# The query spread over the heads moved from GpSimd to ScalarE, with a third buffer

## What was changed

ScalarE writes `q_bd` itself: for each of the two groups and each of the four heads one activation reads `ps_qk` and writes that head's 16 columns of every block, with the head mask folded into a scale and a bias per channel. That is eight activations of 128 x 224 in place of two. GpSimd's two multiplications of 128 x 896 per band and `q_sb` are gone. `q_bd` has three buffers, taken by the band number modulo 3, where it had two. The mask is loaded earlier and the tables are made once by VectorE.

```diff
-        q_sb = sb("q_sb", [P, 2, G, BT])
-        q_bd = sb("q_bd", [P, 2, G, NT, HG, QQ])
+        q_bd = sb("q_bd", [P, 3, G, NT, HG, QQ])
+        own_scale = sb("own_scale", [P, HG])
+        own_bias = sb("own_bias", [P, G, HG])
...
 # TensorE, scores
-                            for count in due(q_spread, j.lin(G, G)):
-                                pe.wait_ge(q_spread, count)
+                            for count in due(q_kept, j.lin(1, 1)):
+                                pe.wait_ge(q_kept, count)
...
-                                    qs = q_bd[:, j.parity, g, 2 * pair + t].rearrange("p h q -> p (h q)")
+                                    qs = q_bd[:, j.c % 3, g, 2 * pair + t].rearrange("p h q -> p (h q)")
...
 # VectorE, once
+                dve.tensor_scalar(own_scale[:], own_sb[:], SCALE, None, ALU.mult).then_inc(mask_cast, 1)
+                dve.wait_ge(mask_cast, 2)
+                for g in range(G):
+                    dve.tensor_scalar(own_bias[:, g], own_sb[:], bq_sb[:, g:g + 1], None, ALU.mult).then_inc(mask_cast, 1)
...
 # ScalarE, k == 2
-                        for count in due(q_spread, j.lin(G, G)):
-                            act.wait_ge(q_spread, count)
-                        for g in range(G):
-                            mm = act.activation(q_sb[:, n2.parity, g], ps_qk[:, g], ACT.Identity, bias=bq_sb[:, g:g + 1], scale=SCALE)
+                        for count in due(scores_made, j.lin(BATS)):
+                            act.wait_ge(scores_made, count)
+                        for g in range(2):
+                            for hh in range(HG):
+                                mm = act.activation(q_bd[:, n2.c % 3, g, :, hh, :], ps_qk[:, g].rearrange("p (t q) -> p t q", t=NT),
+                                                    ACT.Identity, bias=own_bias[:, g, hh:hh + 1], scale=own_scale[:, hh:hh + 1])
                         mm.then_inc(q_kept, 1)
...
 # GpSimd
-                    if k in (1, 2) and n1.inside:
-                        g = k - 1
...
-                        pool.tensor_tensor(
-                            q_bd[:, n1.parity, g],
-                            q_sb[:, n1.parity, g].rearrange("p (t q) -> p t q", t=NT).unsqueeze(2).broadcast_to([P, NT, HG, QQ]),
-                            own_sb[:].unsqueeze(1).unsqueeze(3).broadcast_to([P, NT, HG, QQ]),
-                            ALU.mult).then_inc(q_spread, 1)
```

More of the change, by code:

```diff
@@ L306, in build @@
         q_kept = sem("q_kept", NBANDS)
-        q_spread = sem("q_spread", G * NBANDS)
         v_made = sem("v_made", NBANDS)
@@ L433, in load_tables @@
                 sp.dma_start(low_in[:], lower).then_inc(weights_loaded, 16)
-                sp.dma_start(own_sb[:], own).then_inc(weights_loaded, 16)
             n_vz = 16 * 4
@@ L475, in body @@
                     sp.dma_start(id_sb[:], ident).then_inc(projections_loaded, 16)
+                    sp.dma_start(own_sb[:], own).then_inc(projections_loaded, 16)
                     for dst, src in ((bq_sb, bq), (bk_sb, bk)):
@@ L537, in _ @@
                     sp.wait_ge(x1_stored[p], count)
-            for last_use in (scores_made, values_weighted, logits_kept, heads_low, ln2_turned_kept, q_spread, ranks_made, gate_steps, gate_exponentials, logits_made):
+            for last_use in (scores_made, values_weighted, logits_kept, heads_low, ln2_turned_kept, ranks_made, gate_steps, gate_exponentials, logits_made):
                 sp.wait_ge(last_use, totals[id(last_use)])
@@ L584, in _ @@
         def _(pe):
-            for count in due(projections_loaded, 16 * 8):
+            for count in due(projections_loaded, 16 * 9):
                 pe.wait_ge(projections_loaded, count)
@@ L622, in body @@
                         if j.c == 0 and k == 0:
-                            for count in due(weights_loaded, 16 * 12):
+                            for count in due(weights_loaded, 16 * 11):
                                 pe.wait_ge(weights_loaded, count)
                             pe.wait_ge(projection_weights_low, 5)
-                            pe.wait_ge(mask_cast, 3)
+                            pe.wait_ge(mask_cast, 6)
                         for count in due(exponentials_made, j.lin(BATS, k - 1)):
@@ L1043, in _ @@
             dve.wait_ge(gate_steps, GATE * NBANDS)
-            for used in (values_weighted, heads_high, q_kept, ln1_turned_high, ln2_turned_kept, q_spread, probabilities_made, k_kept, ranks_made, gate_exponentials, ln2_scale):
+            for used in (values_weighted, heads_high, q_kept, ln1_turned_high, ln2_turned_kept, probabilities_made, k_kept, ranks_made, gate_exponentials, ln2_scale):
                 dve.wait_ge(used, totals[id(used)])
@@ L1141, in _ @@
                 act.copy((wq, wk_, wv, wo)[n][0][:], w_raw[:, n]).then_inc(projection_weights_high, 1)
-            act.wait_ge(mask_cast, 1)
+            act.wait_ge(mask_cast, 4)
             def body(j):
@@ L1211, in _ @@
             run(act, body)
-            for used in (scores_made, values_weighted, logits_kept, heads_low, ln2_turned_kept, q_spread, ranks_made, gate_steps, logits_made):
+            for used in (scores_made, values_weighted, logits_kept, heads_low, ln2_turned_kept, ranks_made, gate_steps, logits_made):
                 act.wait_ge(used, totals[id(used)])
```

## The program it belongs to

```python
x = x + conv(ln_c(x), wq, bq, wk, bk, wv, bv, wo, bo)
# in conv:
q = x @ wq.T + bq;  k = x @ wk.T + bk;  v = x @ wv.T + bv
logits = einsum('ndhw,ndkhw->nkhw', q, unfold(k)) * HEAD_DIM ** -0.5   # per head, 49 neighbours
attn = softmax(logits, axis=1)
out = einsum('nkhw,ndkhw->ndhw', attn, unfold(v));  return out @ wo.T + bo
# then
t = t + ffn(ln_t(t), gate_w, gate_b, W1, b1, W2, b2)    # top 2 of 8 experts, gelu
```

## Baseline

| | before |
|---|---|
| time, median of 3 runs | 1793.94 us (1793.2 to 1798.0) |
| the profiled execution | 1795.6 us, span 1793.8 us, granted clock 0.977 |
| busy over the span: PE / DVE / ACT / POOL | 94% / 71% / 57% / 68% |
| chain that ended last, by engine | PE 71%, POOL 10%, issue 9%, DVE 6%, DMA 2% |
| chain, lines of this work | PE ps_qk L594 5%, POOL q_bd L1308 4%, POOL s_sb L1289 3% |

### One profiled run, no edit

One profiled execution on the slowest core, in us unless ns is written; L12 is line 12 of the kernel. 1 busy time (PEld: TensorE's weight loads), 2 busy tenths in 40 slices (PEclk: granted clock), 3 DMA queues, 4 the chain that ended last, 5 costly groups with the idle time before them and its releaser, 6 DMA issues.

```text
span 1793.8 us, 74789 instructions
## 1 busy us (share of the span) xinstructions
PE 1691.6 (94%) x28080; PEld 1514.2 (84%) x28080; DVE 1268.4 (71%) x4245; ACT 1014.1 (57%) x3494; POOL 1217.1 (68%) x1170
## 2 busy tenths in 40 slices
PE   5999999999999999999999973999999999999995
PEld 5788888888888888888888763999999999999994
DVE  4577767777776777777777758777777777777773
ACT  3555555555555555555555534666556666555663
POOL 2477777777777777777777764666666666666664
PEclk9999999999999999999999976999999999999998
DMA  4543344343434334343433325777777777777773
GB/s 119 167 120 114 107 113 126 106 121 103 114 106 131 107 106 121 104 121 113 116 106 110 103 77 204 171 176 171 169 171 169 171 174 174 172 169 171 169 174 59
DMA packets 178143, 241.89 MB, mean 135 GB/s; under 512 B 25644, under 2 KB 142908, under 8 KB 177516
## 3 DMA queue, kind: packets, MB, share of 16 engines
q1 hardware_dynamic: 136380, 181.74, 34.6%
q0 software_dynamic: 41408, 55.37, 18.1%
HBM read 155.19 MB, written 84.34 MB: 134 GB/s over the span
## 4 chain that ended last, share of the span: by engine, by line
PE 71%; POOL 10%; issue 9%; DVE 6%; DMA 2%; SPq 0%; ACT 0%; DVEq 0%; POOLq 0%; ACTq 0%
PE pf_h L775 17%; PE pf_y L802 16%; PE ps_s L642 8%; PE ps_qk L594 5%; PE ps_o L670 5%; PE ps_t L653 4%; POOL q_bd L1308 4%; PE ps_vy L747 3%; POOL s_sb L1289 3%; PE ps_vy L707 3%; PE ps_qk L601 3%; PE pf_x L788 2%; PE ps_vy L731 2%; DMA out<-f_y,f_id 2%; PE ps_s L629 2%
## 5 line engine op out<-in xcount | busy, mean ns | idle before, releaser
L1367 POOL DMA_INDIRECT out<-f_y,f_id x212 | 368.0, 1736 | 248.3 <-ACT f_y L1266 201.1
L1289 POOL TENSOR_TENSOR s_sb<-s_sb,rs 128x360 f32<-128x360 f32 x336 | 221.4, 659 | 221.3 <-DVE rs L1017 218.9
L1161 ACT ACTIVATE s_sb<-ps_s,mx 128x120 f32<-128x120 f32 x784 | 276.4, 362 | 87.2 <-DVE mx L1005 87.2
L1325 POOL DMA_INDIRECT slots<-xn,pos x224 | 220.2, 983 | 58.0 <-issue 53.5
L775 PE MATMUL pf_h<-f_xh,f_wh 128*128 128x256 f32 x848 | 250.5, 295 | 2.6 <-DVE f_wl L1094 2.6
L802 PE MATMUL pf_y<-w_hi,f_hh 128*128 x848 | 245.6, 290 | 1.5 <-DVE f_t L1129 1.5
L1094 DVE TENSOR_TENSOR f_wl<-f_w,f_wh 128x1024 fp32r<-128x1024 f32 x106 | 129.9, 1225 | 165.2 <-ACT f_wh L1235 165.2
L1266 ACT ACTIVATE f_y<-f_t,f_cw 128x256 f32<-128x256 f32 x212 | 96.5, 502 | 263.5 <-DVE f_t L1129 263.5
L642 PE MATMUL ps_s<-k_pad,q_bd 128*64 128x70 f32 (+2 forms) x5152 | 244.9, 235 | 0.0
L775 PE MATMUL pf_h<-f_xh,f_wl 128*128 128x256 f32 x848 | 240.5, 284 | 0.0
L775 PE MATMUL pf_h<-f_xl,f_wh 128*128 128x256 f32 x848 | 240.4, 284 | 0.0
(11 more groups left out here) (143 smaller groups left out, 4572.6 us busy)
## 6 DMA issues: line engine op xcount, KB each, us to landing
f_w<-in_W SPq DMA_DIRECT2D x106, 512.0 KB, 4.4
f_x<-slots SPq DMA_DIRECT2D x106, 272.0 KB, 2.8
v_win<-v_pad SPq DMA_DIRECT2D x488, 40.0 KB
v_win<-v_pad SPq DMA_DIRECT2D x244, 60.0 KB
x_in<-in_x SPq DMA_DIRECT2D x56, 224.0 KB, 3.4
v_pad<-v_sb SPq DMA_DIRECT2D x224, 56.0 KB
x_res<-in_x SPq DMA_DIRECT2D x56, 224.0 KB, 2.8
out<-x_sb SPq DMA_DIRECT2D x56, 224.0 KB, 3.2
```

The source lines that it names most:

```text
L1161: mm = act.activation(s_sb[:, kb, t, :], ps_s[kb % 2][:, t], ACT.Exp, bias=mx[:, kb, t:t + 1], accum_out=sm[:, kb, t:t + 1])
L1289: pool.tensor_tensor(s_sb[:, kb, 0:n, :], s_sb[:, kb, 0:n, :], rs[:, kb, 0:n].unsqueeze(2).broadcast_to([P, n, KK]), ALU.mult).then_inc(pr ...
L1325: pool.indirect_dma_start(slots, bass.IndirectOffsetOnAxis(ap=pos[0:HT, o.parity, 2 * h + i:2 * h + i + 1], axis=0), xn2[0:HT, o.parity, h ...
L1367: pool.indirect_dma_start(out, bass.IndirectOffsetOnAxis(ap=f_id[:, i.slot(4), h, :], axis=0), f_y[:, i.slot(4), h, :], None, compute_op=A ...
```

## Measured

Run time went up by 2.7%.

| | before | changed |
|---|---|---|
| time, median | 1793.57 us (4 runs, 1792.9 to 1798.0) | 1842.35 us (4 runs, 1840.2 to 1843.8) |
| ratio | | 1.0267, 95% interval 1.0251 to 1.0283 |
| span of the profiled execution | 1793.8 us | 1842.0 us |

A forecast was written before the change was run, and what follows sets the result against it. The prediction took TensorE to set the pace in attention and summed 1794 us before, plus 22 us of stall, minus 6 us of relief, to 1810 us, with a range of 1786 to 1832.

The forecast's parts named there:

- the direction: Whole kernel: the change was forecast to make it slower, chance 0.65, against 0.22 for faster and 0.13 for the same.
- the length of the burst: ScalarE's eight activations reading the queries, per band: 2.8 us if overlapping as the old pair did, 3.2 us at mean busy time.
- TensorE sets the pace in the attention stretch, so only its waits count: Attention stretch: TensorE busy 941 of 960 us, so work leaving GpSimd is worth only what TensorE waits for it.
- The slack of the key projection: Before TensorE's key projection overwrites the queries' tile, at 516.08: almost 1.9 us of slack per band before the change.
- From the burst to the stall: Burst begun at 513.42 ends at 516.2 to 516.6, key projection at 516.08: stall of 0.3 to 0.7 us per band.
- TensorE cannot make it up: Attention bands: TensorE has no idle time to recover the stall, so 56 x 0.4 = 22 us are lost.
- the copy of the keys absorbs the later exponentials: ScalarE's copy of the keys, idle 1.77 us before it, can absorb the later exponentials; nothing added.
- 6 us for the relief of GpSimd and VectorE: Attention stretch: 6 us gained from GpSimd's two dropped multiplications per band and VectorE's gain, where TensorE idles 19 us in all.
- a normalisation that ran for 1.77 us beside GpSimd's multiplication: VectorE, beside GpSimd's spread: a normalisation of 1.77 us gains too, mostly off the path, within the 6 us allowed.

## Review

### Why the prediction was wrong: the direction held, the stall was more than twice as long

The prediction was 1810 us, in a range of 1786 to 1832; the changed kernel took 1842.35 us, 48.8 us more than before, where 16 were forecast. The main cause: ScalarE's eight activations take 3.55 us in each band, and TensorE, which may overwrite the queries' PSUM tile with the keys only when the last one has read it, waits about 1.0 us per band for them. With six of the eight left out (from the fourth band on), and all the rest of the change kept, the kernel took 1784.31 us, where the kernel before took 1791.34 on the same chip: those six cost some 55 to 58 us, and the rest of the change gives some 7 us or a little more. The step that failed is the length of the burst, put at 2.8 to 3.2 us.

**TensorE sets the pace in the attention stretch, so only its waits count: right.** It was busy for 941 of 960 us of attention before, at the full granted clock. GpSimd lost 185 us of work and ScalarE gained 145 us, and neither sum can be found in the time; 51 us of a new wait on one line can. Moving TensorE's next scores ahead of the key projection, with ScalarE's work unchanged, brought 1842.35 down to 1804.50 us.

**The slack of the key projection: right.** The prediction read it from one band as the 2.66 us from the start of ScalarE's reading to TensorE's first matmul on the keys (513.42 to 516.08). With two activations of the new form in place of eight, so that TensorE has nothing to wait for, the distance is 512.96 - 510.30 = 2.66 us again. The burst started no earlier and no later in relation to TensorE.

**The length of the burst, 2.8 to 3.2 us: the step that failed.** It was carried over from the two activations that read the queries before, 0.456 us each and 0.79 us the pair. Those have a constant for the scale; the new ones read both scale and bias from table columns. They take 568 ns in the mean, and eight take 3.55 us. With a constant scale and nothing else changed, eight took 2.82 us and the kernel 1798.63 us: the lower of the prediction's two lengths, 2.8 us, holds for activations with a constant scale, as the old ones were, and the change reads the scale from a table. Writing adjacent elements in place of 14 pieces left the burst at 3.54 us and the time at 1843.94 us, so the writes are not it. The Trainium skill, in "ScalarE: Activation LUTs" under "What ACT_TABLE_LOAD costs", states that each [128,1] pointer operand adds about 93 ns to an activation; these runs agree, with (3.55 - 2.82) / 8 = 0.091 us.

**From the burst to the stall: right, had the burst been right.** The prediction put the burst's end against TensorE's first matmul on the keys, allowed a little for the semaphore, and so made 0.3 us of stall out of a burst of 2.8 us; with the constant scale the burst took 2.82 us and the weight load waited 0.32 us per band. The same working with 3.55 us gives 3.55 - 2.66 = 0.89 us, and about 1.05 us with that allowance; measured were 1.04 us per band. The allowance has to cover two things that the rows show: 0.05 us from the burst's end to TensorE's start, and 0.11 us by which the weight load, which waits as well, otherwise runs ahead of its matmul. In the band of before (start, duration):

```profile
515.97 0.28 PE L707 MATMUL ps_vy<-wv_hi,xnT_lo 128*112 128x256 f32 x1
515.97 0.30 PEld L594 LDWEIGHTS ps_qk<-xnT_hi,wk_hi 128*128 128x128 f32 x2
516.08 0.38 PE L594 MATMUL ps_qk<-xnT_hi,wk_hi 128*128 128x224 f32 x2
```

Between the kernel with two activations and the changed one a band differs by 19.01 - 17.99 = 1.02 us. In 56 bands it is some 57 us, where the prediction had 56 x 0.4 = 22. With 57 in place of 22, and the 6 us that it allowed for the relief, its sum is 1845 us, against 1842.35.

**TensorE cannot make it up, and the copy of the keys absorbs the later exponentials: right.** The wait ahead of that copy went from 1.77 us to 0.62 us and stayed positive, and no wait of TensorE for the copy or the exponentials appeared in the changed kernel. VectorE does wait for ScalarE's next copy behind the burst, 51.0 us in all (80 to 1020 us) where it waited for none before; TensorE's wait for what VectorE makes of it stayed at 6.6 us, against 6.7.

**6 us for the relief of GpSimd and VectorE: right in sign, somewhat too small.** With two activations per band the kernel is 0.42% faster than before (interval 0.27 to 0.56%), some 7 us, and its first three bands still stall, by about 1 us each. With the constant scale it is 7.3 us slower than before, while the remaining wait of 0.32 us makes 18 us in 56 bands. Both come to about 10 us, an estimate. By one profiled execution of each kernel it is more, 18.26 - 17.99 = 0.27 us per band, or 15 us; single executions of the kernel before differ by up to 9 us, so the size stays open.

The prediction named a normalisation that ran for 1.77 us beside GpSimd's multiplication, mostly off the path. Half of the instructions of that row did so, and its mean fell from 1087 to 410 ns (the kernel before, then two activations per band, 80 to 1020 us):

```profile
L866 DVE TENSOR_SCALAR xn<-x_sb,mv,rs 112x256 f32<-112x256 f32 x102 | 110.5, 1087 | 7.4 <-POOL rs L1298 0.2
L870 DVE TENSOR_SCALAR xn<-x_sb,mv,rs 112x256 f32<-112x256 f32 x102 | 41.1, 410 | 7.4
```

But TensorE's wait that went away is for another one, the first normalisation of the next band's input (`xn<-x_in`). It was 8.0 us in all, and this line is gone with GpSimd relieved (TensorE's waits in the kernel before, then with two activations per band, 80 to 1020 us):

```profile
PE ps_qk L601 <- DVE xn L866: 8.0, 20, 0.5
PE ps_o L670 <- DVE oT_lo L1024: 6.7, 25, 0.3
```

```profile
PE ps_o L670 <- DVE oT_lo L1028: 7.1, 28, 0.3
```

That normalisation itself waits for a GpSimd result, 42.7 us in all before and 33.7 us with the relief; that this is why TensorE's wait went away is argued and not tested. The 1.77 us are another matter: GpSimd's multiplication ran from 515.10 to 516.77, and the normalisation, begun at 515.15, ended at 516.92. The Trainium skill, in "SBUF — State Buffer" under "SBUF: two separate sides", describes a port pair that GpSimd and an instruction of VectorE in a two-port mode (or with two inputs in SBUF) lock against each other for a whole instruction; the fall to 410 ns once GpSimd's multiplication is gone agrees with it, but in which mode the normalisation runs no run here shows.

**What the sum left out: the clock at the start.** In the profiled execution the first output projection came at 69.6 us, 6.0 us later than before. Part of that is the stall, which the sum counts in all bands: TensorE's first matmuls on the keys wait 1.80 and 1.19 us for the first two bursts. But after the first of these waits, which ended at 21.51 us, its granted clock also fell to the lower level, 1.2 GHz (0.54 from 22 to 23 us). The stretches from 20 to 45 us in the changed kernel (columns: stretch, length, busy PE, PEld, DVE, ACT, POOL, clock, DMA share, GB/s):

```profile
20.00:25.00 5.00, 2.52 (x13) 2.28 (x14) 1.97 (x5) 2.25 (x6) 0.00 (x0) 0.71 0.32 92
25.00:30.00 5.00, 3.57 (x17) 3.25 (x18) 0.62 (x1) 0.53 (x1) 0.00 (x0) 0.50 0.00 0
30.00:35.00 5.00, 3.81 (x23) 3.60 (x23) 1.77 (x6) 3.54 (x8) 0.44 (x1) 0.77 0.07 23
35.00:40.00 5.00, 4.03 (x42) 2.96 (x42) 1.51 (x4) 1.52 (x4) 0.25 (x1) 0.57 0.55 127
40.00:45.00 5.00, 5.00 (x49) 4.58 (x47) 0.91 (x3) 3.06 (x15) 0.79 (x1) 0.50 0.49 115
```

In the kernel before the clock was 1.00 in all five, and fell only from 50 to 60 us (0.87 and 0.79 in two stretches of 5 us). What the clock cost can be read from the kernel with two activations from the fourth band on, which does the same work as the changed one until its third burst has begun. Its clock was 0.66 from 25 to 30 us and 1.00 in the other four stretches, and its third burst began 4.6 us sooner (the changed kernel, then that one):

```profile
44.01 3.54 ACT L1184 ACTIVATE q_bd<-ps_qk,own_bias,own_scale 128x224 f32<-128x224 f32 x8 [1.12 <-PE ps_qk L594]
```

```profile
39.38 3.54 ACT L1184 ACTIVATE q_bd<-ps_qk,own_bias,own_scale 128x224 f32<-128x224 f32 x8
```

No instruction differs up to there, so these 4.6 us belong to the execution and not to the change in work between the two, and the clock is the difference that the rows show. Why it fell for longer in the one (after a first wait of 1.80 us on the matmul row) than in the other (1.36 us) stays open, and so does how much of it the other executions of the changed kernel had.

### What to carry to other kernels

Work that is moved from an idle-enough engine to another is priced by who waits for its last instruction, not by the busy shares: here the tile that the burst reads is the one that the bottleneck writes next, and 2.76 us more of ScalarE per band (3.55 against 0.79) cost 1.0 us of TensorE. Take an instruction's duration from a row with the same operands: a scale from a table column in place of a constant was 0.09 us per activation, and with eight in a row the difference between a stall of 0.3 and one of 1.0 us. When the stall can't be shortened, put other work of the waiting engine in front of it: the scores ahead of the key projection gave back 35 to 38 of the 49 us.

### What was not expected of the hardware

The write pattern of ScalarE, 14 pieces of 16 elements 64 elements apart, cost nothing that can be measured (3.55 against 3.54 us for eight). And a stall of 0.82 us per band on the matmul row cost the band 1.02 us: the row of the weight load, with 1.04 us, tells the loss. The weight load normally starts ahead of its matmul (0.11 us in the band of before: 515.97 and 516.08) and here started together with it (both at 506.27). Besides, the matmul row counts idle time only from the end of the matmul before, which otherwise runs 0.17 us into the next one (515.97 + 0.28 against 516.08). How the 0.2 us divide between the two was not separated.
